# Second buffers for p and its transpose, other places for input products, and scores of short steps issued earlier on TensorE

### Which function is being tuned?

```python
def cell(h, x):                                  # B, T, D = 16, 128, 256
    gi = x @ W_ih + b_ih
    gh = h @ W_hh + b_hh
    i_r, i_z, i_n = jnp.split(gi, 3, axis=-1)
    h_r, h_z, h_n = jnp.split(gh, 3, axis=-1)
    r = jax.nn.sigmoid(i_r + h_r)
    z = jax.nn.sigmoid(i_z + h_z)
    n = jnp.tanh(i_n + r * h_n)
    h_new = (1.0 - z) * n + z * h
    return (h_new, h_new)
...
def block(x, c):                                 # H = 16, DH = 128, MLP = 1024
    shift1, scale1, gate1, shift2, scale2, gate2 = jnp.split((c @ ada_w + ada_b)[:, None, :], 6, axis=-1)
    x1 = _ln(x) * (1.0 + scale1) + shift1
    qkv = (x1 @ qkv_w + qkv_b).reshape(Bc, Tc, 3, H, DH)
    q, k, v = (qkv[:, :, 0], qkv[:, :, 1], qkv[:, :, 2])
    attn = jnp.einsum('bthd,bshd->bhts', q, k) * DH ** (-0.5)
    attn = jax.nn.softmax(attn, axis=-1)
    attn_out = jnp.einsum('bhts,bshd->bthd', attn, v).reshape(Bc, Tc, INNER)
    attn_out = attn_out @ out_w + out_b
    x = x + gate1 * attn_out
    x2 = _ln(x) * (1.0 + scale2) + shift2
    h = jax.nn.gelu(x2 @ ffn_w1 + ffn_b1, approximate=False)
    x = x + gate2 * (h @ ffn_w2 + ffn_b2)
    return x
x = x + gru(cond, x)
x = x + block(x, cond)
```

### Which lines change?

Four things change. From step 11 on, p and pT have two sets of buffers, taken in turn by the parity of the step; the second set lies in columns of w_hi and w_lo that hold weights of the heads done ahead. The waits follow: from then on p and its transpose wait for the step before the last, and the transposes count on two semaphores, one for each parity. In the four blocks of the recurrence that have modulation products, the input products are shared out over the steps by `share_m`. And in the short steps of the main loop the scores are issued right behind the values, ahead of the out-projection and P V, where they were last.

```diff
--- before.py
+++ after.py
@@ -61,6 +61,7 @@
 ROW_TILES = {3: (0, 0), 4: (0, 1), 5: (1, 0), 6: (1, 1)}
 STATS, CENTRE, MODULATE = {6: 0, 8: 1}, {10: 0, 11: 1}, {12: 0, 14: 1}
 VAR = 9
+TWO_FROM = 10
 LATER = {4: "rest", 6: 2, 9: 3}
 REST_AT, SUM_AT, LOW_AT = 5, 11, 15
 
@@ -154,13 +155,11 @@
         xn = sb("xn", [P, QUAD, D])
         v_hi = sb("v_hi", [P, 3, N], f16)
         v_lo = sb("v_lo", [P, 3, N], f16)
-        pT_hi = sb("pT_hi", [P, QUAD, T], f16)
-        pT_lo = sb("pT_lo", [P, QUAD, T], f16)
+        pT0 = sb("pT0", [P, 2, N], f16)
         aT_hi = sb("aT_hi", [P, 2, N], f16)
         aT_lo = sb("aT_lo", [P, 2, N], f16)
         prob = sb("prob", [P, QUAD, T])
-        p_hi = sb("p_hi", [P, N], f16)
-        p_lo = sb("p_lo", [P, N], f16)
+        p0 = sb("p0", [P, 2, N], f16)
         mx = sb("mx", [P, QUAD])
         nmx = sb("nmx", [P, QUAD])
         den = sb("den", [P, QUAD])
@@ -213,9 +212,9 @@
         (ln_ag, ln_nat, ln_T, ln_st, ln_ve, ln_rstd, ln_xn, ln_B, ln_y, ln_hi, ln_lo) = sems(
             "ln_ag ln_nat ln_T ln_st ln_ve ln_rstd ln_xn ln_B ln_y ln_hi ln_lo")
         (q_mm, k_mm, v_mm, s_mm, a_mm, o_mm, q_h, k_h, v_h, q_l, k_l, v_l, s_mx, s_nm, s_exp, s_rd, s_pn,
-         p_h, p_l, p_turn, a_h, a_l, o_gated, o_res) = sems(
+         p_h, p_l, p_even, p_odd, a_h, a_l, o_gated, o_res) = sems(
              "q_mm k_mm v_mm s_mm a_mm o_mm q_h k_h v_h q_l k_l v_l s_mx s_nm s_exp s_rd s_pn "
-             "p_h p_l p_turn a_h a_l o_gated o_res")
+             "p_h p_l p_even p_odd a_h a_l o_gated o_res")
         (f_up, f_gelu, f_hi, f_lo, f_down, rest_a, rest_ok, f_out) = sems(
             "f_up f_gelu f_hi f_lo f_down rest_a rest_ok f_out")
         y_out = sem("y_out")
@@ -244,6 +243,25 @@
         def a_late(d):
 
             return d < HEADS - 1 and (d % H in AHEAD or (d + 1) % H in AHEAD)
+
+        p_bufs, pT_bufs = ([(first[:, 0, :], first[:, 1, :]), (w_hi[:, at:at + N], w_lo[:, at:at + N])]
+                           for first, at in ((p0, 0), (pT0, N)))
+
+        def p_parts(d):
+
+            return p_bufs[d % 2 if d > TWO_FROM else 0]
+
+        def pT_parts(d):
+
+            return [half.rearrange("p (j t) -> p j t", j=QUAD) for half in pT_bufs[d % 2 if d > TWO_FROM else 0]]
+
+        def turned(d):
+
+            return (p_even, p_odd)[d % 2], 32 * (d // 2 + 1)
+
+        def p_before(d):
+
+            return d if d <= TWO_FROM else d - 1
 
         def whole_before(d):
 
@@ -300,11 +318,11 @@
 
             def turn(d):
 
-                for half_ok, src, dst in ((p_h, p_hi, pT_hi), (p_l, p_lo, pT_lo)):
+                for half_ok, src, dst in zip((p_h, p_l), p_parts(d), pT_parts(d)):
                     sp.wait_ge(half_ok, d + 1)
                     if d > 0:
-                        sp.wait_ge(a_mm, d)
-                    sp.dma_start_transpose(dst[:, :, :], src[:, :]).then_inc(p_turn, 16)
+                        sp.wait_ge(a_mm, p_before(d))
+                    sp.dma_start_transpose(dst, src).then_inc((p_even, p_odd)[d % 2], 16)
 
             for d in range(HEADS):
                 turn(d)
@@ -573,6 +591,7 @@
 
             products = [(m, k, i) for m in range(GM) for k in range(KD) for i in range(3)]
             share = (0, 0, 7, 9, 22, 25, 31, 32, 36)
+            share_m = (0, 0, 7, 10, 24, 27, 33, 36, 36)
             share_0 = (0, 0, 12, 20, 23, 26, 29, 32, 36)
             share_1 = (0, 5, 10, 14, 19, 23, 28, 32, 36)
             for r in range(NBL):
@@ -600,7 +619,7 @@
                                 pe.wait_ge(xp_lo, r)
                         elif s == 1 and r == 0:
                             pe.wait_ge(xt_lo, 2)
-                        now = share_0 if r == 0 else share_1 if r == 1 else share
+                        now = share_0 if r == 0 else share_1 if r == 1 else share_m if 0 <= r - MOD_FROM < (ADA - G1) // 2 else share
                         x_products(r + 1, products[now[s]:now[s + 1]])
                     if r > 1 and s > 0 and s in AHEAD_PLACE:
                         ahead(NA * (r - 2) + AHEAD_PLACE[s])
@@ -740,7 +759,7 @@
 
             def attend(d):
 
-                pe.wait_ge(p_turn, 32 * (d + 1))
+                pe.wait_ge(*turned(d))
                 if d == 0:
                     pe.wait_ge(qk_l, LAST[1] + 1)
                 if d > 0:
@@ -748,7 +767,7 @@
                 for j in range(QUAD):
                     c = slice(j * T, (j + 1) * T)
                     mm = product(bank[5][:, c], (v_hi[:, d % 3, c], v_lo[:, d % 3, c]),
-                                 (pT_hi[:, j, :], pT_lo[:, j, :]), j == 0, True)
+                                 [half[:, j, :] for half in pT_parts(d)], j == 0, True)
                 mm.then_inc(a_mm, 1)
 
             def up(t):
@@ -828,6 +847,8 @@
                     queries(d + 1)
                 if i in AHEAD or a_late(d - 1):
                     values(d)
+                if i in AHEAD:
+                    scores(d)
                 if not late:
                     project_out(d - LAG)
                 if i not in AHEAD and not a_late(d - 1):
@@ -844,7 +865,8 @@
                     queries(d + 1)
                 if late:
                     project_out(d - LAG)
-                scores(d)
+                if i not in AHEAD:
+                    scores(d)
                 if d in (5, 8):
                     ahead(LAST[2 if d == 5 else 3])
 
@@ -985,8 +1007,8 @@
             def prob_high(d):
                 act.wait_ge(s_pn, d + 1)
                 if d > 0:
-                    act.wait_ge(p_turn, 32 * d)
-                nc.scalar.activation(p_hi[:, :], flat_prob, copy).then_inc(p_h, 1)
+                    act.wait_ge(*turned(p_before(d) - 1))
+                nc.scalar.activation(p_parts(d)[0], flat_prob, copy).then_inc(p_h, 1)
 
             def softmax(d):
                 act.wait_ge(s_nm, d + 1)
@@ -1290,7 +1312,7 @@
 
             def prob_low(d):
                 dve.wait_ge(p_h, d + 1)
-                tt(p_lo[:, :], flat_prob, p_hi[:, :], ALU.subtract).then_inc(p_l, 1)
+                tt(p_parts(d)[1], flat_prob, p_parts(d)[0], ALU.subtract).then_inc(p_l, 1)
 
             def softmax(d):
                 dve.wait_ge(s_exp, d + 1)
```

### What did one profiled run look like?

The page is one execution under the profiler, slowest core; times in us unless marked ns, Lnnn a source line. Parts: engine busy times, 40 slices in busy tenths (PEclk is TensorE's granted clock), DMA queues, the critical chain, the costliest instruction groups (busy, mean ns, idle before and its releaser), DMA issues.

```text
span 754.3 us, 25863 instructions
## 1 busy us (share of the span) xinstructions
PE 724.2 (96%) x10644; PEld 534.1 (71%) x10644; DVE 580.0 (77%) x1625; ACT 488.7 (65%) x1665; POOL 104.7 (14%) x134
## 2 busy tenths in 40 slices
PE   6899999999999989999999999999999999999997
PEld 5688888888888766767667677676676766644554
DVE  5778877888888877777778888788887888834643
ACT  4456555665565566677777677777678777766453
POOL 0322222223232210000001011010110101000040
PEclk9899998999999999999999999999999999999999
DMA  6311121111121002222222312222222231310001
GB/s 234 102 45 45 46 69 63 45 46 44 46 62 55 3 16 43 44 43 42 46 43 43 50 37 56 38 50 44 44 43 43 43 49 37 48 25 28 29 1 56
DMA packets 77869, 36.75 MB, mean 49 GB/s; under 512 B 70539, under 2 KB 73783, under 8 KB 77751
## 3 DMA queue, kind: packets, MB, share of 16 engines
q1 hardware_dynamic: 77175, 33.52, 19.5%
q10 hardware_dynamic: 576, 1.57, 0.6%
HBM read 16.20 MB, written 2.10 MB: 24 GB/s over the span
## 4 chain that ended last, share of the span: by engine, by line
PE 83%; DVE 6%; DMA 4%; ACT 3%; issue 2%; SPq 2%; DVEq 0%; POOL 0%; POOLq 0%
PE bank L428 20%; PE bank L430 19%; PE bank L429 19%; PE bank L535 12%; PE bank L543 5%; PE bank L448 4%; DMA pT_lo<-p_lo 3%; DVE h_hi L1210 2%; SPq L307 2%; ACT zg L936 1%; DVE nu L1204 1%; PE bank L435 1%; PE bank L464 1%; PE bank L457 1%; DMA x<-in_x 0%
## 5 line engine op out<-in xcount | busy, mean ns | idle before, releaser
L428 PE MATMUL bank<-y_hi,w_hi 128*128 128x512 f16 (+2 forms) x496 | 140.6, 301 | 0.3 <-DVE qk_lo L1187 0.2
L430 PE MATMUL bank<-y_lo,w_hi 128*128 128x512 f16 (+2 forms) x496 | 140.8, 302 | 0.0
L429 PE MATMUL bank<-y_hi,w_lo 128*128 128x512 f16 (+2 forms) x496 | 140.7, 302 | 0.0
L535 PE MATMUL bank<-h_hi,whh_hi 128*128 128x16 f16 x1536 | 110.9, 173 | 14.1 <-DVE h_hi L1210 11.7
L535 PEld LDWEIGHTS bank<-h_hi,whh_hi 128*128 128x128 f16 x1536 | 89.5, 96 | 36.7 <-DVE h_hi L1210 34.5
L996 ACT ACTIVATE prob<-bank,nmx 128x128 f32<-128x128 f32 x256 | 90.4, 366 | 29.7 <-DVE nmx L1285 29.7
L535 PE MATMUL bank<-h_hi,whh_lo 128*128 128x16 f16 x1536 | 108.7, 172 | 0.0
L535 PEld LDWEIGHTS bank<-h_hi,whh_lo 128*128 128x128 f16 x1536 | 90.0, 96 | 0.1
L428 PE MATMUL bank<-w_hi,y_hi 128*128 128x128 f16 x512 | 89.1, 219 | 0.5 <-DVE v_lo L1289 0.5
L429 PE MATMUL bank<-w_hi,y_lo 128*128 128x128 f16 x512 | 89.1, 219 | 0.0
L430 PE MATMUL bank<-w_lo,y_hi 128*128 128x128 f16 x512 | 89.1, 219 | 0.0
(11 more groups left out here) (156 smaller groups left out, 2161.6 us busy)
## 6 DMA issues: line engine op xcount, KB each, us to landing
stage<-in_weights SPq DMA_DIRECT2D x16, 640.0 KB, 3.9
x<-in_x SPq DMA_DIRECT2D x16, 128.0 KB, 3.8
out<-xr SPq DMA_DIRECT2D x3, 512.0 KB, 3.1
xr<-in_ada_r SPq DMA_DIRECT2D x1, 1024.0 KB, 7.6
pT_hi<-p_hi SPq DMA_TRANSPOSE x64, 2.4
pT_lo<-p_lo SPq DMA_TRANSPOSE x64, 2.5
xr<-in_W_ih ACTq DMA_DIRECT2D x2, 384.0 KB, 3.8
xr<-in_W_hh ACTq DMA_DIRECT2D x2, 384.0 KB, 5.8
```

The source lines that it names most:

```text
L428: mm(ps, w[0], a[0], start=start, stop=False, skip_group_check=True)
L429: mm(ps, w[1], a[0], start=False, stop=False, skip_group_check=True)
L430: return mm(ps, w[0], a[1], start=False, stop=stop, skip_group_check=True)
L535: nc.tensor.matmul(out(m0 + m), half[:, k, (m0 + m) * P:(m0 + m + 1) * P], h_hi[:, k * B:(k + 1) * B, 1], start=False, stop=False, skip_gr ...
```

### How long did it take before?

| what | value |
|---|---|
| time, median of 3 runs | 754.05 us (753.44 to 758.32) |
| profiled execution, its own time | 756.14 us |
| its span in the trace | 754.3 us |
| TensorE, matmuls busy | 724.2 us (96%) |
| VectorE busy | 580.0 us (77%) |
| ScalarE busy | 488.7 us (65%) |
| TensorE busy in 400 to 500 us | 99.83 us |
| TensorE busy in 20 to 100 us | 73.83 us |
| transposes of p, issue to landing | 2.4 and 2.5 us |

### What did the forecast say?

Where the change acts, TensorE's own stream of products was taken as the bound, so only gaps could be won. The terms summed as 754.05 - 1.5 - 0.5 + 1.0 = 753.0 us, range 750.6 to 755.6 us.

### Did it help?

New time over old: 1.0069, so slower.

| kernel | median | runs | ratio to the kernel before, 95% interval |
|---|---|---|---|
| before | 753.88 us | 20 | |
| changed | 759.34 us (756.65 to 762.54) | 20 | 1.0069 (1.0055 to 1.0084) |

The change made the kernel 0.69% slower, 5.2 us by the ratio. The profiled execution of the changed kernel has a span of 758.6 us, 4.3 us more than the 754.3 before.

The account below looks back on a forecast made before the run.

Parts of the forecast that it names:

- second buffers for p and its transpose: At P V: TensorE's waits for the transposed p_lo, 2.6 us in all, credited with 1.5 us, the part after 400 us.
- 0.5 us saved in the recurrence: In four blocks with modulation products, the last step takes 0.27 us longer; half of that was kept as saving, some 0.5 us.
- scores that wait for exponentials: In 15 short steps, early scores need the exponentials of the step before and stand still for the hand-off: 1.0 us lost.
- The hand-off: Where early scores follow the values, they wait after the last exponential's read: estimated 0.07 us in each of 15 short steps.
- The reading that the early scores bring little: In short steps: softmax comes earlier, but V and gated output come in between, and TensorE had hardly a wait to lose.
- The strongest way to a slower kernel: In 15 short steps, exponentials queue behind other ScalarE work: 0.3 us each, 4.5 us, giving 756.6 us; no separate chance given.

### Why was the prediction wrong?

The prediction was 753.0 us, with 750.6 to 755.6 us as its range, against 754.05 us before; the changed kernel took 759.34 us, 0.69% (0.55 to 0.84%) more than before. It stood on three terms: 1.5 us saved by second buffers for p and its transpose, 0.5 us saved in the recurrence, 1.0 us lost by scores that wait for exponentials.

**The main cause is the early scores of the short steps.** (A short step is one whose head had its queries and keys made ahead, during the recurrence.) With them alone put into the kernel before, it took 0.60% more (0.45 to 0.75%) and its attention, from the first to the last maximum of the scores, 391.48 us instead of 385.47 us. With them alone taken out of the changed kernel the attention fell from 388.68 to 382.57 us, and the ratio to the kernel before from 1.0069 to 0.9985. Both ways they cost 6 us of attention, where the prediction had 1.0 us.

**The step that failed: it looked only at what the moved scores wait for, and not at what their move does to those they passed.** The hand-off that it did price, 0.07 us in each of 15 short steps, was an estimate that it took from no row, but it was sized about right in the changed kernel: in 12 of 14 places the scores start 0.11 to 0.12 us after the matmul ahead of them where 0.06 us is the pace, and in all 14 they lose 1.1 us. But P V (probabilities times values), which the scores passed, thereby became the last work of the short step, 0.67 us of matmuls closer to the out-projection that needs its result. Before, those scores had given ScalarE and VectorE that much time to split the output into its halves. In 3 of 14 places this interval was already used up: in one of them, in the kernel before, the out-projection started 0.24 us after the last matmul of the values, 0.18 us behind its pace. With 0.67 us less room the same place shows a gap of 0.85 us. In the other 11 places no gap stood before, and 0.33 to 0.37 us stand there now. In all, the out-projection starts 6.6 us behind TensorE's pace where it was 0.8 us, and its weight loads waited 6.7 us for the output's low half, in 15 places, where they had waited 0.8 us. The whole attention adds up: 5.8 us more before the out-projection and 1.0 us more before the scores, less 3.9 us that P V no longer waits, is 2.9 us, of the 3.2 us by which the attention grew.

**The low half was late by VectorE's order, not by its own input.** In the changed kernel its high half was ready at 460.40 us and VectorE had been idle since 460.20, but the low half of the queries stood ahead of it and waited 1.33 us for ScalarE; the low half of the output came at 462.19. The high half of these queries, in turn, stood on ScalarE behind the output's high half, which had itself waited 1.04 us for P V; no run changed the order on ScalarE. With the two low halves swapped on VectorE, and nothing else, the waits fell from 6.7 to 0.6 us and the attention to 385.33 us. That is still 2.8 us above the 382.57 us of the kernel with the scores in their old place: the early scores themselves then start 2.6 us behind the pace, in 14 places, against 0.2 us, and the listed waits there are for the exponentials.

**The reading that the early scores bring little was right, but too mild.** The maximum on VectorE does come earlier: from one maximum to the next most short steps take 4.67 us instead of some 5.3 to 6.0. The step behind takes it back: in one such pair 4.68 and 7.57 us stand where 5.27 and 6.57 us stood. TensorE was the limit, and an earlier softmax bought nothing.

**The second buffers were sized a little too low.** Alone they made the kernel 0.28% faster (0.14 to 0.42%), 2.1 us, where 1.5 us had been credited; the attention became 2.1 us shorter in that profile and 2.9 us in the one with the new shares as well. The prediction counted only the waits after 400 us although the buffers serve from step 11 on, whose scores come before 350 us, and it took the listed waits as the whole loss. One of them is listed with 0.48 us, and its matmul started 0.86 us after the one ahead, 0.65 us more than those columns take. By such starts P V was 4.1 us late in all in the kernel before, and still 2.0 us late with the second buffers alone.

**The recurrence went the other way.** The new shares did shorten the four blocks that have modulation products, from 64.31 to 64.02 us, so 0.3 us of the 0.5 us was there. Yet with the new shares alone the kernel took 0.22% more (0.02 to 0.42%). What differs is the granted clock: 0.9871 on average in 55 runs of four kernels with the new shares, 0.9910 in 70 runs of kernels without, with a spread of 0.004 from run to run. Over the runs of the changed kernel a clock of 0.982 goes with about 762 us and one of 0.995 with about 757 us, so 0.0039 is worth some 1.5 us, an estimate that fits the 1.7 us of the shares alone. Taking the new shares out of the changed kernel moved its ratio from 1.0069 to 1.0049, and out of the kernel with its scores in place from 0.9985 to 0.9972; the intervals overlap each time, and the three go the same way. That the kernels with the new shares lose some 1 to 2 us by a lower clock is likely; that the shares are what lowers it is not shown. The lowered stretches lie in the first 140 us, but for one in the last microseconds, and at other places in each profile. In the changed kernel's profile the mean was 0.75 in 20 to 60 us and 1.00 in 60 to 140 us, in the one before 0.91 in 20 to 60 us and 0.87 in 100 to 140 us. The first block whose shares were changed starts at 63.97 us in the changed kernel, so in that profile no stretch of those blocks was lowered, and neither was one in the profile of the new shares alone; the profile of the early scores alone, with the old shares, has the same 0.75 and 1.00. The Trainium skill, in "TensorE: Matmul & The Clock Gate", section "What's actually happening", says that the chip watches how busy the array has been, in windows that run freely, so that the same kernel varies from run to run. The spread of granted clocks among runs of one kernel here agrees (0.982 to 0.995). Why the averages of the two groups differ stays open.

The terms, taken alone, add up: 0.60% for the early scores, -0.28% for the buffers and 0.22% for the shares make 0.54%, against 0.69% measured, within the intervals. The strongest way to a slower kernel that the prediction named, exponentials that come late in many short steps (756.6 us), was not it: the kernel did get slower, but what TensorE waited for was the output's low half.

### What carries over to other kernels?

When work is moved ahead on the engine that limits, list what it passes, and for each of these find the consumer and the room between the two: the moved piece may have been the cover of that hand-over. A gap at a consumer, even one of 0.18 us, says that the room there is zero: at those 3 places all of the 0.67 us arrived, and at the 11 places without a gap half of it. And where an operation whose input is ready stands behind one that still waits on the same engine, the swap of the two is the cheap repair; here it removed 6.1 us of held-up weight loads and won 3.35 us of attention.

### What did the runs show that was not expected?

- A listed wait of a matmul is less than the loss: 0.17 us listed went with 0.33 us beyond the pace of the columns, 0.69 with 0.85 and 0.48 with 0.65, each time some 0.16 us more. The pace is 0.056 us for 128 columns and 0.216 us for 512. The Trainium skill, in "TensorE: Matmul & The Clock Gate", section "Wait — 56ns, not 53.3ns?", has 55.6 and 215.7 ns from start to start at the full clock; the starts in these traces agree.
- The average granted clock went with the sharing of the input products: 0.9864 to 0.9878 in the four kernels with one sharing, 0.9900 to 0.9920 in the kernels with the other, though the number of products is the same. That the sharing causes it is not shown.
